# A transformer layer: the next batch's x fetched one pass earlier, its row statistics taken two tiles at a time

## What was changed

The fetch of x is taken from the start of each pass. That of batch 1 is issued ahead of the passes, before the first copy of the shifts; that of batch b + 2 in pass b, after the reload of group 0's rows, behind a wait on `xin_used`. The statistics of the eight tiles, in periods 1 and 2 before, are taken two tiles at a time in periods 1, 5, 9 and 13, and each pair has its own variance step on VectorE and its own root on GpSimd, which `norm_tile` waits for at each even tile.

```diff
-    STATS_AT_PERIOD = {1: (0, 1), 2: (2, 3)}
     FIRST_X = 4
+    STATS_AT_PERIOD = {FIRST_X - 3 + 4 * i: i for i in range(RT // 2)}
...
+            def rows_in(b):
+
+                sp.wait_ge(xin_used, n(xin_used))
+                sp.dma_start(xin[:, :, :], x_rows[b]).then_inc(x_in, 16)
...
+            rows_in(1)
             shift(0)
 
             def body(b, carry, nxt):
-                if nxt:
-                    sp.wait_ge(xin_used, n(xin_used))
-                    sp.dma_start(xin[:, :, :], x_rows[b + 1]).then_inc(x_in, 16)
-                else:
-
+                if not nxt:
                     sp.wait_ge(xin_used, n(xin_used))
...
                     parts_out((2, 3), 4)
                     stack(0)
+                if b + 2 < B:
+                    rows_in(b + 2)
                 shift(3)
...
-            def roots_of_rows(m):
+            def roots_of_rows(t0, t1):
 
                 pool.wait_ge(var_ready, n(var_ready))
-                nc.gpsimd.tensor_tensor(rstd[:, 0:m], var[:, 0:m], minus_half[:, 0:m], ALU.pow).then_inc(rstd_ready, 1)
+                nc.gpsimd.tensor_tensor(rstd[:, t0:t1], var[:, t0:t1], minus_half[:, t0:t1], ALU.pow).then_inc(rstd_ready, 1)
...
-                    if nxt and p == max(STATS_AT_PERIOD):
-                        roots_of_rows(RT)
+                    if nxt and p in STATS_AT_PERIOD:
+                        t = 2 * STATS_AT_PERIOD[p]
+                        roots_of_rows(t, t + 2)
...
-            def rows_var(m):
+            def rows_var(t0, t1):
 
                 own()
-                for t in range(m):
+                for t in range(t0, t1):
                     nc.vector.bn_aggr(mv[:, t, :], stats[:, t, :])
                 own()
-                nc.vector.tensor_scalar(var[:, 0:m], mv[:, 0:m, 1], 1e-5, None, ALU.add).then_inc(var_ready, 1)
+                nc.vector.tensor_scalar(var[:, t0:t1], mv[:, t0:t1, 1], 1e-5, None, ALU.add).then_inc(var_ready, 1)
...
                     nc.vector.bn_stats(stats[:, t, :], xin[:, t, :])
-                if i == RT // 2 - 1:
-                    rows_var(RT)
+                if not first:
+                    rows_var(2 * i, 2 * i + 2)
+                elif i == RT // 2 - 1:
+                    rows_var(0, RT)
 
-            def norm_tile(t):
-                if t == 0:
+            def norm_tile(t, first=False):
+                if t == 0 or t % 2 == 0 and not first:
                     dve.wait_ge(rstd_ready, n(rstd_ready))
...
-                    if nxt:
-                        for i in STATS_AT_PERIOD.get(p, ()):
-                            batch_stats(i)
+                    if nxt and p in STATS_AT_PERIOD:
+                        batch_stats(STATS_AT_PERIOD[p])
```

More of the change, by code:

```diff
@@ L574, in _ @@
             nc.gpsimd.memset(vaug[:, :, :, HD:HD + 1], 1.0).then_inc(vaug_made, 1)
-            roots_of_rows(RT)
+            roots_of_rows(0, RT)
             def cast_indices(t):
@@ L607, in body @@
                         elif job[0] == "S":
-                            roots_of_rows(TC)
-                    if nxt and p == max(STATS_AT_PERIOD):
-                        roots_of_rows(RT)
+                            roots_of_rows(0, TC)
+                    if nxt and p in STATS_AT_PERIOD:
+                        t = 2 * STATS_AT_PERIOD[p]
+                        roots_of_rows(t, t + 2)
                     for _ in range(lut_steps(p) if nxt else 0):
@@ L904, in _ @@
             nc.vector.memset(idxT[:, DOWN0 + (OC - 1) * D:], -1.0).then_inc(idx_padded, 1)
-            norm_tile(0)
-            norm_tile(1)
+            norm_tile(0, True)
+            norm_tile(1, True)
             def weights_of_norms():
@@ L940, in _ @@
                     if t + 2 < RT:
-                        norm_tile(t + 2)
+                        norm_tile(t + 2, True)
                     if t == 0:
@@ L1023, in job_part @@
                         chunk_stats(0, range(TC))
-                        rows_var(TC)
+                        rows_var(0, TC)
                     elif kind == "FN":
```

## What the kernel has to compute

```python
def rmsnorm(x, w): return x * rsqrt(mean(x * x, axis=-1) + 1e-6) * w
h = layernorm(x)                                  # rows of 256, eps 1e-5
q, k, v = split(h @ w_qkv + b_qkv, 3)
q, k = rmsnorm(q, q_ln_w), rmsnorm(k, k_ln_w)
p = softmax(where(causal, q @ k.T / sqrt(16), min))       # per head
x = x + (p @ v) @ w_out + b_out
h = layernorm(x)
x = x + (silu(h @ lut[gate_idx].T) * (h @ lut[up_idx].T)) @ lut[down_idx].T
```

## Baseline

| what | before |
|---|---|
| time, median of 3 runs | 871.83 us (871.43 to 871.98) |
| profiled execution | 867.36 us, span 865.5 us |
| busy share PE, DVE, ACT, POOL | 85%, 84%, 60%, 28% |
| chain that ended last: PE, DVE, ACT, DMA | 38%, 38%, 14%, 4% |
| DVE waits that the fetch of x ended (L818) | 2.2 us in all, 2 times |
| fetch of x, three times, 1024 KB each | 6.8 us median from issue to landing |
| issue of these fetches | at 78.15, 237.28 and 388.30 us |
| copy of the shifts, `qs<-mcutT`, 64 times 4 KB | 1.8 us median to landing |
| the piece of that copy in the chain at 77.52 us | 3.71 us |

### Its profile

One profiled execution on the slowest core, in us unless ns is written; L12 is line 12 of the kernel. 1 busy time (PEld: TensorE's weight loads), 2 busy tenths in 40 slices (PEclk: granted clock), 3 DMA queues, 4 the chain that ended last, 5 costly groups with the idle time before them and its releaser, 6 DMA issues.

```text
span 865.5 us, 19887 instructions
## 1 busy us (share of the span) xinstructions
PE 737.1 (85%) x7341; PEld 469.4 (54%) x7366; DVE 727.8 (84%) x2189; ACT 521.5 (60%) x1054; POOL 244.0 (28%) x246
## 2 busy tenths in 40 slices
PE   2755888878988887898888789988798999999998
PEld 2522544434554543464544345544356888888887
DVE  7798889999998999998899999899953777766675
ACT  2621687888668787866888886798994112121111
POOL 4510354545345444533445444000000000000000
PEclk9955899999999999999999999999999999999999
DMA  6143001022230102323011221400011101111100
GB/s 208 57 145 90 5 2 50 26 63 87 69 105 2 50 27 63 88 71 103 3 41 35 63 87 52 123 2 4 2 51 49 49 25 37 37 50 49 50 25 24
DMA packets 53627, 46.94 MB, mean 54 GB/s; under 512 B 7734, under 2 KB 47257, under 8 KB 53532
## 3 DMA queue, kind: packets, MB, share of 16 engines
q1 hardware_dynamic: 51532, 43.37, 16.9%
q10 hardware_dynamic: 2000, 2.31, 0.8%
HBM read 28.61 MB, written 16.78 MB: 52 GB/s over the span
## 4 chain that ended last, share of the span: by engine, by line
PE 38%; DVE 38%; ACT 14%; DMA 4%; issue 3%; SPq 1%; ACTq 1%; POOL 0%; DVEq 0%; POOLq 0%
DVE maxj L865 11%; ACT probs L750 10%; DVE mfull L869 9%; PE sc L1297 8%; PE ov L1383 5%; PE mx L1438 5%; PE mx L1165 5%; DVE picked L1086 4%; PE sc L1217 3%; PE mx L1190 3%; PE mx L1297 3%; DMA xin<-in_L_attn_x_dram 2%; DVE xnT L998 2%; PE sc L1212 2%; DVE hhi L999 1%
## 5 line engine op out<-in xcount | busy, mean ns | idle before, releaser
L750 ACT ACTIVATE probs<-sc,escale 128x512 f32<-128x512 f32 (+1 forms) x640 | 379.0, 649 | 67.8 <-PE sc L1217 57.1
L615 POOL TENSOR_TENSOR wlook<-wlook,picked 128x484 f32<-128x484 f32 x144 | 178.0, 1243 | 251.9 <-DVE picked L1086 251.4
L865 DVE CUSTOM_DVE_ANT_0 maxj<-mx,causal 128x128 bf16<-128x128 f32 (+3 forms) x512 | 219.6, 488 | 10.1 <-PE mx L1190 8.2
L869 DVE TENSOR_REDUCE mfull<-mx 128x1 f32<-128x512 f32 x256 | 163.0, 684 | 19.3 <-PE mx L1190 19.1
L1383 PE MATMUL ov<-probs,vaug 128*32 128x256 f32 (+1 forms) x2560 | 159.0, 366 | 0.0
L1190 PE MATMUL mx<-ks,qs 48*128 48x512 f16 (+3 forms) x768 | 116.4, 340 | 48.1 <-DVE mfull L869 20.3
L1217 PE MATMUL sc<-qs,ks 50*128 50x256 f16 (+1 forms) x1280 | 118.5, 263 | 27.7 <-ACT probs L750 27.0
L1383 PEld LDWEIGHTS ov<-probs,vaug 128*32 128x32 f32 x2560 | 67.0, 109 | 68.4 <-issue 40.4
L561 POOL TENSOR_TENSOR rstd<-var,minus_half 128x4 f32<-128x4 f32 (+1 forms) x12 | 15.4, 1284 | 291.4 <-DVE var L805 291.4
L704 ACT ACTIVATE probs<-sc 128x512 f32<-128x512 f32 x40 | 23.9, 598 | 119.4 <-PE sc L1297 85.1
L1217 PEld LDWEIGHTS sc<-qs,ks 50*128 50x128 f16 x1280 | 47.2, 95 | 83.2 <-ACT probs L750 66.5
(11 more groups left out here) (147 smaller groups left out, 1255.1 us busy)
## 6 DMA issues: line engine op xcount, KB each, us to landing
parts_scratch<-parts SPq DMA_DIRECT2D x16, 512.0 KB, 3.2
qs<-parts_scratch SPq DMA_DIRECT2D x90, 64.0 KB, 2.2
ks<-parts_scratch SPq DMA_DIRECT2D x90, 64.0 KB, 2.2
xres<-in_L_attn_x_dram SPq DMA_DIRECT2D x32, 128.0 KB, 2.2
x_scratch<-x2t SPq DMA_DIRECT2D x32, 128.0 KB, 1.7
xin<-x_scratch SPq DMA_DIRECT2D x8, 512.0 KB, 4.1
out_dram<-x2t SPq DMA_DIRECT2D x32, 128.0 KB, 1.8
xin<-in_L_attn_x_dram SPq DMA_DIRECT2D x3, 1024.0 KB, 6.8
```

The costliest lines, as they stand in the source:

```text
L615: nc.gpsimd.tensor_tensor(w, w, picked[:, step % 2, 0:LW], ALU.add).then_inc(picked_free, 1)
L750: nc.scalar.activation(probs[:, u % NPROBS, par * HP:(par + 1) * HP, 0:w], sc_bank(u, par)[:, :, 0:w], ACT.Exp, scale=escale[:, 0:1]).then ...
L865: last = nc.vector.tensor_tensor_reduce(out=maxj[:, k, col:col + w], in0=src, in1=causal[:, BANK - w:], scale=1.0, scalar=LEAST, op0=ALU.a ...
L869: last = nc.vector.reduce_max(mfull[:, at], src, AX_X)
```

## Expected

VectorE, busy 13.85 to 14.26 of 16 us early in a pass, was taken to bound the kernel almost one for one. Sum: 871.8 - 2.2 - 1.0 + 1.8 - 1.2 = 869.2 us, range 866.5 to 871.9.

## On the chip

About level: a run takes 0.49% more time than it did.

The changed kernel takes 873.0 us in the median (868.9 to 876.8), the kernel before, run beside it, 868.8 us (865.6 to 872.0). The ratio is 1.0049, with a 95% interval of 1.0034 to 1.0063: slower, by about 4.2 us.

What follows compares the result with a forecast made beforehand.

Steps and rivals of the forecast that it cites:

- The waits for x go: VectorE's standstills for x of the next batch vanish, since the fetch is issued in the pass before: 2.2 us off.
- An earlier start of pass 0: At the start, x fetched while SyncE's queue is empty starts first scores about 1.5 us sooner; 1.0 us off survives.
- Price of the added variance steps: On nearly full VectorE, each further variance step costs about 0.2 us for a small operation and drains: 1.8 us on.
- Moved work is partly absorbed: Row statistics, 2.1 us per pass, move to later periods where VectorE idles 1.7 us: 0.4 us a pass, 1.2 off.
- The other way that the prediction named: Extra VectorE-GpSimd waits hold up TensorE 0.5 us at nine places, later periods also carrying evictions: about 874 us; slower 0.13.

## Looking back

### Why the prediction was wrong

**Main cause.** The moved statistics make TensorE wait in periods 10, 11 and 14 of a pass, and behind these waits its granted clock may fall from 2.4 to 1.2 GHz. In the profiled execution it fell (a drop) three times there, at 1.56, 1.56 and 1.53 us, and once in periods 28 and 29 at 8.66 - 6.35 = 2.31 us, 7.0 us in all; the kernel before had two drops, both in period 4, at about 1.2 and 1.1 us. That is 4.6 us more, against a measured loss of 4.2 us (ratio 1.0049, 1.0034 to 1.0063). For periods 10 to 15 it is shown, not only argued: with TensorE given repeats of transposes to do in these stalls, and nothing else changed, the changed kernel took 866.8 us instead of 873.0 us, with no drop there; the kernel before with the same repeats gained nothing (1.0009, 0.9994 to 1.0025). The runs without a profile agree: the mean granted clock is 0.960 over 21 runs of the changed kernel, 0.965 over 35 of the kernel before and 0.966 over 12 of the changed kernel with the repeats. At the 5.2 us for each 0.01 that the changed kernel's own runs give, that difference is worth some 3 us (an estimate), so between 3 and 4.6 us is what can be said of the clock's part.

**A related case.** The page "TensorE: Matmul & The Clock Gate" of the Trainium skill, section "A second HAM failure mode: psum-queue depth-cycling", tells of a kernel that goes through PSUM banks in turn, in which TensorE idles briefly and often between groups of matmuls and the clock goes to and fro. The trace agrees in kind: the waits ahead of the drops here are short, two of them for a PSUM bank (1.02 us in period 10, 1.11 us in period 14), one for `xn` (0.45 to 0.73 us in period 10).

**One change at a time.** By medians, moving the fetch alone took 2.4 us off (869.1 to 866.7 us). Taking the variance step four times in place, in periods 1 and 2, put 4.1 us on (870.8 us). Moving the pairs to periods 5, 9 and 13 put on another 2.2 us (873.0 us), for which the prediction had 1.2 us off.

**The waits for x go: right.** The prediction took 2.2 us off for them. With the fetch alone moved, the kernel took 866.7 us, ratio 0.996 (0.9934 to 0.9986), and period 3 lost 0.5 us in pass 1 and 1.8 us in pass 2.

**An earlier start of pass 0: wrong.** The prediction took 1.0 us off because the first copy of the shifts would no longer share the queue with the fetch. The time from its issue to the first scores is 5.6 us before and 5.8 us after, and 5.2 to 5.7 us in the five kernels of the experiments, whichever of the two comes first. So the 3.71 us of that copy in the chain of waits were not the fetch's doing.

**Price of the added variance steps: mis-sized.** It was put at 0.2 us a step, 1.8 us in all. In the timeline of the kernel with four steps in periods 1 and 2 each added step takes about 0.37 us of VectorE, 3.3 us in all, and by the medians it is 4.1 us. The prediction counted the operation on the variances and the gaps beside it, and took the aggregates as free, being the same in number. They are not: four pairs take 4 x 0.25 = 1.0 us where eight in a row took 0.64 us, and each pair waits for the end of the statistics ahead of it.

**Moved work is partly absorbed: the reason was wrong.** The prediction took 1.2 us off, because VectorE idled 1.7 us of 16 in the later stretch. What counts in the rows is whether TensorE waits for the very operation behind the insertion. Put in in period 5, the 1.15 us cost 0.17 us (period 7); in periods 9 and 13 they cost all of it (2.86 to 3.57 and 5.93 to 6.38 us, then 3.37 to 4.52 us). The gain in period 4 was 6.57 to 4.30 us. With the drops taken out, periods 3 to 17 are 0.8 us shorter in pass 1 and 1.0 us in pass 2 than with the four steps left in periods 1 and 2. At full clock, then, the move saved more than the 0.4 us a pass that were taken off; the clock turned that into a loss.

**The step that failed.** The sum was made at a fixed clock: the moved work was taken at 1.2 us off, and the waits that it makes on TensorE had no price of their own. With the drops of both kernels taken out, the three passes of the changed kernel are about 1.3 us shorter (3.3 us longer as profiled, less 4.6 us). And with the stalls filled, so that the clock holds, the changed kernel is 2.2 us faster than the kernel before (0.9975, 0.9952 to 0.9997), close to the 2.6 us that were forecast. That closeness is in part luck: the start gave nothing and the added steps cost about twice what was taken, against a larger gain from the move and the drops in period 4, which the changed kernel no longer has.

**The other way that the prediction named.** It gave about 874 us for the case that waits between VectorE and GpSimd hold TensorE up. The number is near the measured one, the mechanism is not: with all these exchanges, but in periods 1 and 2, the kernel took 870.8 us, and in the trace of the changed kernel no wait of VectorE in the passes is ended by a root from GpSimd.

**What stays open.** The drop in periods 28 and 29 shows in four of seven profiled kernels, the one before with repeats among them, though nothing that the change touches differs there; I can't say what sets it off. The changed kernel with repeats and the one with the fetch alone moved have intervals that overlap (0.9952 to 0.9997 and 0.9934 to 0.9986), so which of the two is faster isn't settled. Where the clock fell was read from one execution of each kernel; of the other runs only the mean clock is known.

### What to carry to other kernels

Before moving work between stages, look at the granted clock of the stretch it leaves and of the one it enters: here 1.15 us of added waiting cost 2.7 us where the clock fell behind it (periods 14 and 15 of pass 1). Check in the timeline which operation TensorE waits for next; the mean idle time of the engine did not tell it. Putting the moved work behind that operation, not ahead of it, suggests itself, but no run here tried it. Where such a stall can't be avoided, harmless work on TensorE inside it can be cheaper than idling, and it is a quick test of whether the clock is the cause. Look at the mean clock of all runs as well: it tells whether what one profile shows is usual.

### What the runs showed of the hardware

- The clock fell behind several short waits, not behind a long one: in period 14 of pass 1 TensorE was busy for 1.80 us of the 3.40 us ahead of the drop, with no single idle time over 1.11 us. Not every such place was followed by a drop: in the profile of the changed kernel, 3 of the 6 places in periods 11 and 15 were, and in pass 1 of the kernel before a single wait of 2.11 us, in period 4, was not.
- Transposes on TensorE kept its clock up. The added work was transposes alone, 36 more for three passes, and no drop was left in periods 10 to 15, against 10.2 us at the lower level without them; the mean clock over all runs went from 0.960 to 0.966. The Trainium skill, "TensorE: Matmul & The Clock Gate", section "Part 4: PE-mode transpose", says that transposes do not count as TensorE being busy in the way that matmuls do. The measurement differs from that, for these transposes of 32-bit numbers, and it decides.
- At 1.2 GHz the periods concerned grew by 1.1 to 1.6 us for 3.4 us of lower clock. Half speed for 3.4 us puts off at most 1.7 us of TensorE's work, so in periods 11 and 15 (1.53 to 1.56 us) nearly all of that reached the end of the pass, in period 4 (1.1 to 1.2 us) about two thirds.
- One program differs between its executions by up to 0.9% (868.9 to 876.8 us over 21 runs), which is as wide as five drops, and wider than the effect of the change. Most of it goes with the granted clock: the mean of the fastest run is 0.965, of the slowest 0.951.
